# A new issue order in all stages, group sums on GpSimd, and the second expert layer in halves

### What is the reference?

```python
# block 1: time mixing, then channel mixing, both through a spiking threshold
k, v, r = xk @ Wk, xv @ Wv, sigmoid(xr @ Wr)
x = x + lif((r * wkv(w_decay, u_first, k, v)) @ Wo)      # wkv, lif: recurrences over the 2048 steps
x = x + lif(sigmoid(xr @ fWr) * (square(relu(xk @ fWk)) @ fWv))   # fWk: 256 -> 1024

# block 2: experts, 16 of them, on tokens of 32 numbers
t = (x @ Wm + bm).reshape(-1, 32)                        # 8 heads
w = softmax(t @ expert_emb); topw, topi = top_k(w, 2)
eo = gelu(t @ W1[e] + b1[e]) @ W2[e] + b2[e]             # for every expert e, hidden 128
out = sum of the two chosen eo, weighted by topw, @ Wo + bo
```

### What was edited?

Six things are done at once.

- The one order `MERGED` is replaced by an order for each phase: `FIRST`, `FILL1`, `FILL2`, the loop's `MERGED`, `DRAIN1`, `DRAIN2` and `TAIL`.
- The sum over the four groups of experts is made on GpSimd: VectorE writes the first group's product into `acc` and the others into `cw` (now 4 buffers), and GpSimd adds each of those to `acc` (labels a1 to a15, 12 adds of 128x1024 per chunk). `combine` then takes 4 matmuls rather than 16.
- A piece of the second expert layer is issued in two halves (y0 and y0_, four matmuls each), and their places among the first layer's turns are no longer fixed by the code, but by the order. The first `combine` moves from after turn 36 to after y9.
- In `mix`, ScalarE's exponentials are issued in two pieces, the first of them before the tanh of `r`.
- The preparation of the later weights (`prepare_b`) is issued in three pieces among the first chunk's `mix`; it stood behind it.
- In the last stage, GpSimd's root, VectorE's last step `fz` and the store are placed anew.

```diff
--- before.py
+++ after.py
+TMP = 4
+ADDS = 12
+Q0_AT, CB0_AT = 44, 43
 WB = 2
 HALF_TS = 16 * 16
 
-MIX = """xl st0 sm0 ap0 t1 at ct d1 mxk mxv mxr k k_ ke v v_ ve r r_ re o dl ex pq nm y u u_ li ft sm1 fl""".split()
+MIX = """xl st0 sm0 ap0 t1 at ct d1 mxk mxv mxr k k_ ke v v_ ve o dl ex r r_ re ex2 pq nm y u u_ li ft sm1 fl""".split()
...
-MERGED = """l0 l1 d2 e0 q1 l2 e1 l3 w0 xl cb1 e2 e3 out mx2 l4 l5 r2 z r2_ e4 y0 e5 l6 rr e6 c0 l7 f0 f0_ e7 l8 l9 y1 g0 w1
-c1 f1 e8 l10 e9 e10 l11 f1_ st0 e11 sm0 l12 g1 e12 l13 y2 l14 f2 e13 l15 w2 e14 f2_ e15 l16 c2 ap0 g2 e16 s0 s1
-l17 n5 w3 t1 y3 at l18 xb d1 ct e17 f3 e18 w4 c3 l19 f3_ e19 l20 l21 e20 y4 g3 mxk e21 l22 k e22 l23 e23 k_ w5
-l24 ke mxv e24 c4 mxr l25 y5 o e25 s2 w6 l26 fz st kv s3 c5 l27 e26 l28 kv1 e27 e28 l29 kv2 kv3 y6 l30 gt dl c6
-e29 li2 xf l31 e30 w7 v l32 e31 e32 v_ l33 y7 e33 c7 ap3 ve l34 l35 e34 ap4 r e35 r_ l36 re q0 ex l37 cb0 e36 y8
...
+MERGED = """l0 d2 l1 mx2 e0 e1 l2 l3 e2 q1 l4 e3 xl l5 cb1 out e4 z l6 e5 e6 r2 w0 r2_ l7 rr e7 l8 y0 y0_ f0 f0_ e8 g0 c0 l9
+w1 y1 f1 e9 l10 s0 xb l11 f1_ e10 y1_ st0 e11 g1 l12 l13 f2 n5 e12 w2 f2_ e13 g2 c1 l14 l15 y2 sm0 e14 y2_ e15
+l16 ap0 c2 l17 t1 y3 a1 e16 at ct w3 e17 y3_ s1 l18 e18 w4 f3 a2 l19 f3_ e19 d1 l20 e20 c3 l21 y4 g3 mxk y4_ e21
+l22 w5 k mxv s2 l23 e22 c4 k_ w6 e23 ke mxr l24 e24 l25 y5 o y5_ e25 s3 kv l26 kv1 fz e26 l27 c5 kv2 l28 e27 l29
+kv3 e28 l30 dl gt e29 y6 li2 y6_ e30 l31 e31 l32 e32 v c6 xf l33 l34 e33 e34 v_ l35 ap3 a3 ap4 y7 ve a5 ft2 w7
+y7_ e35 fl2 ex r r_ c7 re y8 l36 y8_ ex2 w8 w9 t4 l37 e36 e37 pq l38 e38 c8 a6 l39 e39 l40 l41 e40 st a7 y9 nm
+yt y9_ l42 e41 c9 e42 a9 l43 w10 e43 pj l44 e44 l45 q0 xs l46 e45 e46 cb0 y pj_ th l47 e47 y10 y10_ l48 l49 tl0
...
+FIRST = """xl st0 sm0 ap0 t1 at ct d1 mxk mxv mxr pb0 k k_ ke v v_ ve o dl pb1 ex r r_ re ex2 pq nm y pb2 u u_ li ft sm1 fl""".split()
+FILL1 = """d2 mx2 r2 r2_ rr f0 f0_ g0 s0 f1 f1_ g1 f2 xl f2_ g2 st0 f3 sm0 s1 ap0 f3_ g3 s2 t1 at d1 mxk mxv mxr ct kv s3
...
@@ -176,7 +212,8 @@
 
         ts = sb("ts", [P, H, N], F32R)
         g = sb("g", [P, GS, 2, N])
-        cw = sb("cw", [P, CW, 2, N])
+        cw = sb("cw", [P, TMP, 2, N])
+        acc = sb("acc", [P, NP, 2, N])
         wbs = sb("wbs", [P, WB, 2, N])
         comb = sb("comb", [P, KB, N])
 
...
 
             def experts(m):
-                yield from ()
+                for u in range(UNITS):
+                    q, gg = u // NG, u % NG
+                    if gg:
+                        j = 3 * q + gg - 1
+                        yield f"a{u}"
+                        pool.wait_ge(s["c_ok"], m * UNITS + u + 1)
+                        if gg > 1:
+                            pool.wait_ge(s["acc_ok"], m * ADDS + j)
+                        pl.tensor_tensor(acc[:, q], acc[:, q], cw[:, j % TMP], ALU.add).then_inc(s["acc_ok"], 1)
 
...
@@ -490,18 +535,20 @@
                 yield "ve"
                 act.wait_ge(s["k_ps"], n * 3 + 2)
                 q.did(sc.copy(V, mseg))
+                yield "ex"
+                x = Steps(act, s["act_wkv"], n, 4)
+                act.wait_ge(s["wkv"], n * WKV + 6)
+                x.did(sc.activation(cols(A2), DL, ACT.Exp))
+                x.did(sc.activation(F, DL, ACT.Exp, scale=-1.0))
                 yield "re"
                 act.wait_ge(s["k_ps"], n * 3 + 3)
                 q.did(sc.activation(TH, mseg, ACT.Tanh, scale=0.5))
                 q.end()
-                yield "ex"
-                q = Steps(act, s["act_wkv"], n, 4)
-                act.wait_ge(s["wkv"], n * WKV + 6)
-                q.did(sc.activation(cols(A2), DL, ACT.Exp))
-                q.did(sc.activation(F, DL, ACT.Exp, scale=-1.0))
+                yield "ex2"
                 for k in range(KB):
-                    q.did(sc.activation(blk(E_, k), blk(DL, k), ACT.Exp, bias=uw[:, k:k + 1], scale=-1.0))
-                q.end()
+                    x.did(sc.activation(blk(E_, k), blk(DL, k), ACT.Exp, bias=uw[:, k:k + 1], scale=-1.0))
+                x.end()
+
...
@@ -546,25 +593,26 @@
                     e = i % E
                     sc.activation(g[:, i % GS], hp[i % 2][:, :, :], ACT.Gelu,
                                   bias=b1t[:, e:e + 1]).then_inc(s["g_ok"], 1)
-                    if i == TURNS // 2 + 3:
-                        yield "cb0"
-                        act.wait_ge(s["cm_ps"], START["cm_ps"] + m * 2 + 1)
-                        act.wait_ge(s["x_out"], START["x_out"] + m * 16)
-                        sc.copy(comb[:, 0, :], rp[:, 0, :]).then_inc(s["cm_ok"], 1)
+
+            def second(m):
+                yield "cb0"
+                act.wait_ge(s["cm_ps"], START["cm_ps"] + m * 2 + 1)
+                act.wait_ge(s["x_out"], START["x_out"] + m * 16)
+                sc.copy(comb[:, 0, :], rp[:, 0, :]).then_inc(s["cm_ok"], 1)
...
@@ -587,6 +635,7 @@
 
             def prepare_b():
                 p = Steps(dve, s["wpre"], 0, WPRE_B, WPRE_A)
+                yield "pb0"
                 dve.wait_ge(s["w_b"], B_LOADS * 16)
                 p.did(ve.tensor_scalar(fwv[:, :, :], fwv[:, :, :], 0.25, None, ALU.mult))
                 dve.wait_ge(s["w_c"], C_LOADS * 16)
@@ -594,15 +643,18 @@
                 p.did(ve.tensor_copy(w1s[:, :, :], w1raw))
                 p.did(ve.tensor_reduce(mean_w[:, 0:KB], fo[:, :, :], AX.X, ALU.add))
                 p.did(ve.tensor_reduce(mean_w[:, KB:KB + 1], bo_b[:, :], AX.X, ALU.add))
+                yield "pb1"
+                p.settle()
+                for r in (1, 3):
+                    q = slice(HD * r, HD * r + HD)
+                    p.did(ve.tensor_tensor(w1s[q, :, :], w1raw[q, :, :], w1s[q, :, :].bitcast(F32), ALU.subtract))
+                yield "pb2"
                 p.did(ve.memset(embs[:, :, :], 0.0))
+                p.did(ve.tensor_scalar(mean_w[:, :], mean_w[:, :], 1.0 / C, None, ALU.mult))
                 p.settle()
-                p.did(ve.tensor_scalar(mean_w[:, :], mean_w[:, :], 1.0 / C, None, ALU.mult))
                 for r in range(4):
                     q = slice(HD * r, HD * r + HD)
                     p.did(ve.tensor_copy(embs[q, r, :], embf[q, :]))
-                    if r % 2:
-                        p.did(ve.tensor_tensor(w1s[q, :, :], w1raw[q, :, :], w1s[q, :, :].bitcast(F32), ALU.subtract))
-                p.settle()
                 for k in range(KB):
                     p.did(ve.tensor_scalar(fo[:, k, :], fo[:, k, :], mean_w[:, k:k + 1], None, ALU.subtract))
                 p.did(ve.tensor_scalar(bo_b[:, :], bo_b[:, :], mean_w[:, KB:KB + 1], None, ALU.subtract))
...
@@ -927,7 +979,7 @@
                 q.did(ve.tensor_tensor(wgt, hh, xx, ALU.mult))
                 q.end()
 
-            def experts(m):
+            def experts(m, first=False):
                 uses = [0] * WB
                 per = [len(range(i, UNITS, WB)) for i in range(WB)]
                 for u in range(UNITS):
@@ -936,11 +988,14 @@
                     i = u % WB
                     uses[i] += 1
                     dve.wait_ge(s[f"wb{i}"], (m * per[i] + uses[i]) * 16 * EG)
-                    if u % CW == 0:
-                        dve.wait_ge(s["cm_ps"], START["cm_ps"] + m * 2 + u // CW)
-                    gg = u % NG
-                    ve.scalar_tensor_tensor(cw[:, u % CW], rp[:, :, :], b2t[:, gg:gg + 1], wbs[:, i],
-                                            ALU.add, ALU.mult).then_inc(s["c_ok"], 1)
+                    q, gg = u // NG, u % NG
+                    j = 3 * q + gg - 1
+                    if gg == 0:
+                        dve.wait_ge(s["cm_ps"], START["cm_ps"] + m * 2 - 1 + q // 2)
+                    elif not first or j >= TMP:
+                        dve.wait_ge(s["acc_ok"], m * ADDS + j - TMP + 1)
+                    ve.scalar_tensor_tensor(cw[:, j % TMP] if gg else acc[:, q], rp[:, :, :], b2t[:, gg:gg + 1],
+                                            wbs[:, i], ALU.add, ALU.mult).then_inc(s["c_ok"], 1)
 
...
@@ -961,15 +1016,14 @@
                 q.end()
 
             prepare_a()
-            run(MERGED, mix(0, first=True))
-            prepare_b()
-            run(MERGED, mix(1), channel(0, first=True))
-            run(MERGED, mix(2), channel(1), experts(0))
+            run(FIRST, mix(0, first=True), prepare_b())
+            run(FILL1, mix(1), channel(0, first=True))
...
@@ -1079,36 +1133,15 @@
 
             def combine(m, c):
 
-                pe.wait_ge(s["c_ok"], m * UNITS + CW * c + CW)
-                for gg in range(NG):
-                    for r in range(4):
-                        t = te.matmul(rp[HD * r:HD * r + HD, c, :], stack[:, :], cw[:, (r // 2) * NG + gg, r % 2, :],
-                                      start=gg == 0, stop=gg == NG - 1)
+                pe.wait_ge(s["acc_ok"], m * ADDS + 6 * c + 6)
+                if c == 0:
+                    pe.wait_ge(s["c_ok"], m * UNITS + Q0_AT // EG - 1)
+                for r in range(4):
```

(152 more changed lines are left out.)

### What did one profiled run look like?

One profiled execution on the slowest core, in us unless ns is written; L12 is line 12 of the kernel. 1 busy time (PEld: TensorE's weight loads), 2 busy tenths in 40 slices (PEclk: granted clock), 3 DMA queues, 4 the chain that ended last, 5 costly groups with the idle time before them and its releaser, 6 DMA issues. The chain is left out here.

```text
span 2448.8 us, 32156 instructions
## 1 busy us (share of the span) xinstructions
PE 2152.3 (88%) x9824; PEld 951.2 (39%) x9824; DVE 1398.3 (57%) x1892; ACT 1471.7 (60%) x1518; POOL 237.9 (10%) x397
## 2 busy tenths in 40 slices
PE   2567999898999989899998989999898999989886
PEld 1223344343434434343443434344343444434332
DVE  4554565747556474756657475664747556472422
ACT  1114665766666676766666566656766665675664
POOL 2101001010100101010010101001010100101000
PEclk8687999999999999999999999999999999999999
DMA  4002242333324232332423233232323323232442
GB/s 97 9 28 82 69 115 86 96 90 93 110 79 112 80 98 87 103 101 84 110 74 99 86 103 99 86 102 83 96 89 97 105 80 105 86 94 83 112 125 69
DMA packets 119720, 220.44 MB, mean 90 GB/s; under 512 B 34496, under 2 KB 64064, under 8 KB 119616
## 3 DMA queue, kind: packets, MB, share of 16 engines
q1 hardware_dynamic: 119616, 219.42, 31.3%
HBM read 164.79 MB, written 20.97 MB: 76 GB/s over the span
## 5 line engine op out<-in xcount | busy, mean ns | idle before, releaser
L547 ACT ACTIVATE g<-hp,b1t 128x1024 f32<-128x1024 f32 x1024 | 1083.4, 1114 | 568.7 <-PE hp L1095 566.2
L1095 PE MATMUL hp<-ts,w1s 128*128 128x512 f32 x2048 | 745.6, 468 | 97.6 <-ACT g L547 97.5
L942 DVE SCALAR_TENSOR_TENSOR cw<-rp,b2t,wbs 128x1024 f32<-128x1024 f32 x256 | 328.2, 1282 | 430.0 <-PE rp L1109 404.2
L1109 PE MATMUL rp<-g,w 128*32 128x512 f32 x4096 | 516.1, 623 | 56.5 <-DVE cw L942 25.5
L1095 PEld LDWEIGHTS hp<-ts,w1s 128*128 128x128 f32 x2048 | 350.4, 191 | 531.3 <-ACT g L547 296.2
L1009 PE MATMUL mp<-c,fwk 128*128 128x512 f32 x512 | 243.8, 605 | 8.0 <-ACT AT L473 4.5
L1109 PEld LDWEIGHTS rp<-g,w 128*32 128x32 f32 x4096 | 110.1, 111 | 331.2 <-issue 258.9
L1049 PE MATMUL mp<-c,fwv 128*128 128x512 f32 x512 | 227.2, 592 | 1.2 <-ACT s L489 1.2
L438 POOL TENSOR_TENSOR c<-c 128x1024 f32<-128x1024 f32 x64 | 120.7, 1895 | 240.1 <-ACT c L520 237.7
L1049 PEld LDWEIGHTS mp<-c,fwv 128*128 128x128 f32 x512 | 97.0, 190 | 106.4 <-issue 102.5
L1009 PEld LDWEIGHTS mp<-c,fwk 128*128 128x128 f32 x512 | 95.2, 191 | 108.0 <-issue 86.8
(11 more groups left out here) (158 smaller groups left out, 2010.4 us busy)
## 6 DMA issues: line engine op xcount, KB each, us to landing
wbs<-wd SPq DMA_DIRECT2D x1024, 128.0 KB, 2.6
ts<-c SPq DMA_DIRECT2D x512, 64.0 KB, 2.0
xt<-in_L_attn_x SPq DMA_DIRECT2D x16, 512.0 KB, 4.8
c<-in_L_attn_x SPq DMA_DIRECT2D x16, 512.0 KB, 4.4
xps<-c SPq DMA_DIRECT2D x16, 512.0 KB, 3.7
xpf<-xps SPq DMA_DIRECT2D x16, 512.0 KB, 3.8
out<-comb SPq DMA_DIRECT2D x16, 512.0 KB, 2.8
wd<-c SPq DMA_DIRECT2D x16, 256.0 KB, 2.1
```

Of the source, the lines that this page charges most:

```text
L547: sc.activation(g[:, i % GS], hp[i % 2][:, :, :], ACT.Gelu, bias=b1t[:, e:e + 1]).then_inc(s["g_ok"], 1)
L942: ve.scalar_tensor_tensor(cw[:, u % CW], rp[:, :, :], b2t[:, gg:gg + 1], wbs[:, i], ALU.add, ALU.mult).then_inc(s["c_ok"], 1)
L1095: t = te.matmul(hp[i % 2][:, h, :], w1s[:, e, :], ts[:, 2 * q + h, :], start=True, stop=True)
L1109: t = te.matmul(rp[HD * j:HD * j + HD, i, :], w2[:, EG * gg + j, :], g[:, (EG * u + j) % GS, i, :], start=True, stop=True)
```

### How long did it take before?

| what | us |
|---|---|
| time, median of 3 (lowest, highest) | 2453.38 (2452.49, 2453.70) |
| the profiled execution: its own time | 2450.57 |
| its span on the core | 2448.8 |
| TensorE matmuls busy | 2152.3 (88%) |
| ScalarE busy | 1471.7 (60%) |
| VectorE busy | 1398.3 (57%) |
| GpSimd busy | 237.9 (10%) |
| TensorE busy in the stretch from 0 to 200 us | 91.9 of 200 |
| in the stretch from 1400 to 1800 us | 369.4 of 400 |
| in the stretch from 2200 to 2449 us | 208.7 of 249 |

### What was expected?

TensorE was taken to bound the kernel where the change acts. Terms of 87 + 49 + 20 + 20 - 25 = 151 us gained gave about 2,302 us; the prediction was 2,305 us, range 2,255 to 2,375 us.

### Faster or slower?

Run time went down by 3.4%.

The changed kernel takes 2370.45 us (median of 4; 2365.56 to 2374.95) against 2453.54 us for the kernel before (median of 4; 2452.49 to 2454.07). The ratio is 0.9661, with a 95% interval of 0.9642 to 0.9681: about 83 us less. The profiled execution took 2371.23 us, with a span of 2369.4 us.

A forecast was written before the change was run, and what follows sets the result against it.

The forecast's parts named there:

- three terms of 49, 20 and 20 us: Gains expected from shorter Gelu waits, a hidden wait for the first combined half's copy, and new fill and drain orders.
- TensorE bounds the loop, with short waits in between: In the loop, TensorE is busy about 92% of a 142.8 us pass; its waits are short and frequent.
- The smaller combine: Three quarters of the 1,024 combine matmuls go, taking about 87 us of 116.5 us off TensorE.
- Less waiting for Gelus: Second-layer halves between first-layer turns occupy TensorE while a Gelu runs: half of 97.5 us of waits, 49 us.
- The wait for the copy of the first combined half: The later first combine, with two first-layer turns behind it, hides most of a 25.2 us TensorE wait: 20 us.
- Fill and drain: Orders of their own for the kernel's start and end, with earlier weight preparation, gain 20 us.
- the 22.4 us wait: A TensorE wait in the fill, to be shortened by moving weight preparation into gaps of the first chunk.
- The adds: 192 GpSimd adds of about 1.9 us each, 364 us on a mostly idle engine, cost 25 us by estimate.
- The way to end slower that was named: Every add stalls a VectorE step on the routing or recurrence path by 1.7 us: about 2,600 us; slower: chance 0.05.

### Why the prediction came out as it did

The kernel became 83 us faster because its new orders (with the second layer in halves and the first `combine` later) took 108 us of TensorE's waiting and slow stretches away and the smaller `combine` took 64 us, while GpSimd's adds cost 89 us. This was shown by three kernels on the way from before to after: with the new orders, but the adds cut to 4 numbers per partition and 16 matmuls in each `combine`, the kernel took 2344.7 us; with 4 matmuls 2281.2 us; with full adds, the changed kernel itself, 2370.5 us. The prediction said 2,305 us in a range of 2,255 to 2,375 us. The direction was right, and so was the sign of each term; the sum was not. It had 151 us of gain: the orders earned 19 us more than their three terms of 49, 20 and 20 us, the smaller `combine` 23 us less, and the adds cost 64 us more. That the time still lies in the range, 5 us from its upper end, is owed to the width of the range and in part to luck, the orders' extra gain.

- **TensorE bounds the loop, with short waits in between.** Right. Each of the steps above is matched by the sum of TensorE's busy time and its waits: between short and full adds they grow by 39 and 48 us.
- **The smaller combine: 87 us expected, 64 us measured.** In the trace its busy time fell by 81 us, 116.5 to 35.6 us. Part of it had covered for other engines; when the 12 matmuls were taken out of each `combine` under short adds, TensorE's busy time fell by 75 us and the waits grew by 14 us.
- **Less waiting for Gelus: 49 us expected.** The changed kernel's trace shows 28 us less (97.5 to 69.9 us), and only 6 us of these in the loop's 12 passes (62.9 to 56.6 us). The reason given, the halves of the second layer, earns little. They do cut this wait: with the pieces whole it was 108.4 us. But then the waits for VectorE's products and for the routing were shorter, and the kernel took 2376.1 us, 6 us more. What earned the gain was where all pieces stand: with the loop order of before and everything else changed, the kernel took 2458.1 us, 88 us more, with Gelu waits of 100.0 us.
- **The wait for the copy of the first combined half: 20 us expected.** The wait went as said, 25.2 us before and none after. What that alone is worth in time was not measured.
- **Fill and drain: 20 us expected.** By the traces 30 us went ahead of the first load in the loop and 21 behind the last. These 51 us hold shares of the other terms too, such as 21 us of the Gelu waits, so they can't be set against the 20. One reading was wrong: the 22.4 us wait, which the earlier preparation of weights was to shorten, is the one ahead of TensorE's first matmul, 22.4 us into the span. The preparation ran only from 79.3 to 88.9 us, and the wait stayed at 22.3 us. What the preparation had delayed was the first chunk's channel mix: TensorE's longest wait for that fell from 14.7 to 5.1 us. A wait of 13.7 us for the spike check fell to 2.0 us, but a new one of 11.0 us for a step of the routing stands at nearly the same time.
- **The adds: 25 us charged, 89 us measured.** This is the term that was mis-sized: "VectorE has slack, so I charge 25 us in all, by estimate". One normalising step had taken 2,080 ns against a median of 403. Reading that as a wait for GpSimd was right, but it was not one step: 14 of the 64 had taken 2.05 to 2.08 us, each beside one of GpSimd's squares, which the median hides. An add was taken to last 1.9 us, like a square; it lasted 2.5 us. VectorE was idle for 43% of the span before, but the slack was not where the adds fell. Their cost is not the time of GpSimd: with two steps of GpSimd of about the same length that move next to nothing, the kernel took 2290.4 us, 9 us more than with short adds alone. The remaining 80 us come with the data. While a full add runs, some VectorE instructions do not get on: VectorE's busy time is 1614 us with full adds and 1391 us with short ones, for the same 1,892 instructions. A step of the routing (`c<-c,rsm`, 128x512) took 2.60 us in the mean and 0.68 us with short adds, and the transpose of the routing weights, which follows it, made TensorE wait for 31.4 us in place of 4.5 us. On top, TensorE's granted clock in the loop was 0.98 and not 1.00.

The Trainium skill, in its page "SBUF — State Buffer", section "Who interferes with whom", states that VectorE and GpSimd share one pair of ports as an exclusive lock, and that a VectorE instruction with two SBUF inputs contends with a GpSimd instruction that reads SBUF. This trace agrees: the routing step has two SBUF inputs, started 0.44 us into an add of 2.76 us, and ended 0.55 us behind it.

The way to end slower that was named was that each of the 192 adds delays a VectorE step on the path, for about 2,600 us. With the new orders the holds did come, 222 us of VectorE's busy time, but less than half of that reached the kernel's time. The sums on GpSimd alone, in the order of before, took 2558.7 us, 106 us more than the kernel before. That is near the named figure, though not shown to be by its mechanism: TensorE waited 46.8 us for the sums and 61.3 us for the copy behind them, the granted clock in the loop was 0.94, and no run tells late sums from held steps there.

Even in the new order the sums on GpSimd lose: they earn 64 us of matmuls for 89 us of adds. That a kernel with correct sums and no adds in the new orders would be faster than the changed one is an inference, since the two kernels that show it leave the sums out; the old 8 buffers of `cw` do not suffice for the later first `combine`, and it wasn't tried. Nor was an order in which the adds meet fewer of the steps that they hold.

### What carries over to other kernels?

Moving work from the bounding engine to GpSimd is priced by what its data traffic does to VectorE's instructions near the path, not by GpSimd's idle share: look in the trace for VectorE instructions whose longest duration is several times the median, count how many are that long (here 14 of 64, under a median that showed nothing), and ask how many more would meet the new work. The cheap test is to shrink the moved work to a few elements and leave all waits in place; if the time falls by more than the move had saved, the move is a loss. It tells the price only, since the shrunk kernel leaves the work out. When one change reorders everything and moves work too, run each part alone, since here the part that looked like the gain cost 106 us by itself in the old order, and a good order paid for it.
